# State scan of a Mamba layer: order of a broadcast and a sum on TensorE

## The edit

On TensorE, a turned scan whose next job is a broadcast scan no longer runs its sum behind its own slot; the broadcast scan's slot is filled first, and behind it come two sums. All sums remain, in the same order among themselves.

```diff
+                summed = 0
                 for j, (kind, n) in enumerate(jobs):
                     if kind == "out" and n == BATCH - 1:
-                        for last in range(SCANS - AHEAD, SCANS):
+                        for last in range(summed, SCANS):
                             accumulate(last)
                     free(j)
...
-                        if n >= AHEAD:
-                            accumulate(n - AHEAD)
+                        broadcast_next = turned(n) and jobs[j + 1][0] == "scan" and not turned(n + 1)
+                        while summed <= n - AHEAD and not broadcast_next:
+                            accumulate(summed)
+                            summed += 1
```

## What the kernel has to compute

```python
def step(s, inp):
    d_t, B_t, C_t, u_t = inp
    dA = jnp.exp(d_t[..., None] * A)
    dBu = d_t[..., None] * B_t[:, None, :] * u_t[..., None]
    s = s * dA + dBu
    y = jnp.einsum('bds,bs->bd', s, C_t)
    return (s, y)
```

## Where the time went without the edit

| | |
|---|---|
| median of 3 runs | 1937.74 us (1934.85 to 1940.5) |
| profiled execution | 1939.86 us, span 1937.9 us |
| mean granted TensorE clock | 0.922 |
| busy over the span: PE, DVE, ACT, POOL | 82%, 69%, 63%, 27% |
| stage of the scan, 136 to 548 us: PE, DVE, ACT, POOL busy | 358.37, 349.87, 331.12, 317.45 us of 412 us; granted clock 0.97 |

### Profiler output for the unedited kernel

How to read it: one execution, slowest core, us unless ns; L and a number is a source line. 1 busy time by engine, 2 the same in 40 slices (tenths; PEclk the granted TensorE clock), 3 DMA queues, 4 the chain that set the end, 5 groups by cost and what they waited for, 6 DMA issues and landing times. The chain is left out here.

```text
span 1937.9 us, 26971 instructions
## 1 busy us (share of the span) xinstructions
PE 1590.6 (82%) x9989; PEld 943.6 (49%) x10011; DVE 1345.4 (69%) x1684; ACT 1220.8 (63%) x2288; POOL 516.2 (27%) x364
## 2 busy tenths in 40 slices
PE   6968888898873178998678888888887769999997
PEld 3644444444433133994333333333332448888886
DVE  4768889898936742674678777787872368666665
ACT  5968889797821021453626667676776438888885
POOL 1017778787830057572000000000000000000000
PEclk9989999999985589999859999999999779999999
DMA  3136454555415011454461110101100033111101
GB/s 127 70 137 224 173 205 175 205 184 196 141 39 199 0 53 54 139 173 111 99 213 34 20 35 18 35 19 35 29 8 2 0 122 109 53 45 48 51 11 44
DMA packets 94371, 176.18 MB, mean 91 GB/s; under 512 B 15130, under 2 KB 51226, under 8 KB 92570
## 3 DMA queue, kind: packets, MB, share of 16 engines
q1 hardware_dynamic: 87586, 164.47, 26.4%
q0 software_dynamic: 6656, 10.00, 1.6%
HBM read 131.04 MB, written 42.89 MB: 90 GB/s over the span
## 5 line engine op out<-in xcount | busy, mean ns | idle before, releaser
L1758 ACT ACTIVATE attn_prob<-attn_p_s 128x512 f32<-128x512 f32 (+3 forms) x768 | 334.2, 489 | 178.6 <-PE attn_p_s L1626 104.8
L1822 DVE TENSOR_REDUCE attn_mx<-attn_p_m 128x2 f32<-128x1024 f32 (+2 forms) x320 | 345.6, 1114 | 81.4 <-PE attn_p_m L1654 41.2
L706 POOL TENSOR_TENSOR scan_hc<-scan_h,scan_c_bc 128x1024 f32<-128x1024 f32 x128 | 299.2, 2362 | 112.2 <-DVE scan_h L679 111.8
L679 DVE TENSOR_TENSOR_SCAN scan_h<-scan_decay,scan_p_b 128x1024 f32<-128x1024 f32 x128 | 284.3, 2269 | 3.6 <-POOL scan_hc L706 3.6
L585 PE MATMUL scan_p_y<-scan_hc,main_ident 128*128 128x512 f32 x512 | 253.3, 618 | 40.5 <-POOL scan_hc L706 29.9
L2161 DVE TENSOR_TENSOR experts_gl<-experts_g,experts_gh 128x1024 fp32r<-128x1024 f32 x128 | 156.5, 1223 | 102.7 <-ACT experts_gh L2139 102.7
L625 ACT ACTIVATE scan_dub_t<-scan_du_t,scan_b_t 128x128 f32<-128x128 f32 x640 | 195.2, 388 | 40.2 <-PE scan_p_b L552 40.1
L2135 ACT ACTIVATE experts_g<-experts_p_h,later_b 128x1024 f32<-128x1024 f32 x128 | 143.4, 1120 | 70.2 <-PE experts_p_h L2107 70.2
L1673 PE MATMUL attn_p_s<-attn_qs,attn_ks 51*128 51x512 bf16 (+3 forms) x768 | 131.3, 339 | 61.6 <-ACT attn_prob L1758 60.5
L1847 POOL DMA_DIRECT2D attn_qs<-attn_mt x64 | 35.8, 564 | 537.9 <-DVE attn_mt L1809 537.9
L1690 PE MATMUL attn_p_o<-attn_prob,attn_vp 128*9 128x512 f32 (+3 forms) x1536 | 162.4, 496 | 0.0
(11 more groups left out here) (295 smaller groups left out, 2933.0 us busy)
## 6 DMA issues: line engine op xcount, KB each, us to landing
scan_c_bc<-bc_scratch SPq DMA_DIRECT2D x128, 512.0 KB, 3.8
experts_share<-wt_scratch SPq DMA_DIRECT2D x32, 512.0 KB, 3.7
kx_scratch<-attn_parts SPq DMA_DIRECT2D x24, 256.0 KB, 4.9
qx_scratch<-attn_parts SPq DMA_DIRECT2D x24, 256.0 KB, 5.1
attn_ks<-kx_scratch SPq DMA_DIRECT2D x32, 192.0 KB, 4.0
attn_qs<-qx_scratch SPq DMA_DIRECT2D x64, 96.0 KB, 4.1
slots_scratch<-router_fill SPq DMA_DIRECT2D x4, 1320.0 KB, 11.0
experts_xr<-slots_scratch SPq DMA_DIRECT2D x16, 330.0 KB, 3.5
```

Source lines behind the costliest of these rows:

```text
L679: dve.tensor_tensor_scan(h[:, n % SLOTS], decay[:, n % DECAYS], p_b[:, slot], 0.0, ALU.mult, ALU.add).then_inc(s_scan, 1)
L706: pool.tensor_tensor(hc[:, n % SLOTS], h[:, n % SLOTS], c_bc[:, n % CRING], ALU.mult).then_inc(s_hc, 1)
L1758: act.activation(prob[:, n % RING, h, 0:CH - q0], p_s[:, e % 3, 0:CH - q0], ACT.Exp, scale=SCALE).then_inc(s_exp, 1)
L1822: dve.tensor_reduce(mx[:, c, :, pairs[0]:pairs[0] + n, qt:qt + 1], p_m[:, x, :, 0:n * wd].rearrange("p g (h w) -> p g h w", h=n), AX.X, AL ...
```

## Expected

VectorE was taken to set the state scan's pace. About 15 us from broadcast-slot waits plus 4 us behind projections, less 1.8, 1.2 and 1 us, gave near 16 us of gain: 1921.5 us, range 1915 to 1930 us.

## Timing with the edit

The edit saved 1.3% of the run time.

| | before | after |
|---|---|---|
| median | 1937.95 us (4 runs, 1934.85 to 1940.5) | 1912.63 us (4 runs, 1909.14 to 1917.71) |
| profiled execution | 1939.86 us, span 1937.9 us | 1909.14 us, span 1907.1 us |
| scan stage, from the first scan to the last residual | 412.71 us | 383.26 us |
| its mean granted clock | 0.97 | 0.98 |
| the rest of the span | 1525.2 us | 1523.9 us |

The ratio is 0.9872, with a 95% interval of 0.984 to 0.9904. The two profiled executions differ by more, 30.7 us, of which 29.4 us lie in the scan stage. The four times after stand at two levels: 1909.14 and 1909.19 us with a mean granted clock of 0.926 and 0.927 over the span, 1916.08 and 1917.71 us with 0.922 and 0.919; only the first of them was traced.

The account below looks back on a forecast made before the run.

Parts of the forecast that it names:

- regular groups, less ScalarE's pace: State scan: VectorE's 0.59 us idle per three-scan group goes, some 23 times; 1 us taken off for ScalarE's limited idle time.
- groups ahead of the three projections: Ahead of each projection, the 0.59 us saved is absorbed by a scan waiting for GpSimd: 3 times, 1.8 us taken off.
- longer waits: State scan: two or three longer VectorE waits for the broadcast slot each lose 0.6 us.
- behind three projections: Behind each projection, where turn and sum precede the broadcast, the 1.80 us wait falls by about 1.3 us: 4 us more.
- the later sum that ends a sequence: The sum ending a batch comes 0.4 us later for the vector step reading it: 3 times, 1.2 us taken off.
- The way to a slower time: TensorE stands at the broadcast's slot with a sum ready; some 40 swaps each delay work 0.3 us, giving about 1950 us.

## Looking back

### Why the prediction had the direction and the order's mechanism, left out the clock, and had too small a gain

The forecast was 1921.5 us, a gain of 16 us (its terms as written add up to 15.1 us). The median fell by 25.3 us, from 1937.95 to 1912.63 us. The main cause is the one forecast: TensorE fills the broadcast slot before the sum that waits for GpSimd, and VectorE, which sets the pace, no longer waits for it. That is 22.5 us of the 29.4 us by which the scan stage is shorter in the traces; with extra matmuls in TensorE's idle times in both kernels, the new order made the stage 21.6 us shorter, and the time 21.5 us (1933.86 against 1912.38 us, timed on two occasions; 18.4 us, give or take some 4, by the ratio of each to the kernel before beside it). The other 6.8 us are TensorE's clock, which the forecast left out.

| term | forecast | measured from start times |
|---|---|---|
| regular groups, less ScalarE's pace | 20 x 0.59 less 1 = 10.8 us | 21 groups, 12.3 us |
| groups ahead of the three projections | 3 x (0.59 - 0.59) = 0 | 3 x (0.68 - 0.66) = 0.1 us |
| longer waits | 2 or 3 x 0.6 = 1.5 us | 8 waits, 5.4 us |
| behind three projections | 4 us | 3 x 1.72 = 5.2 us |
| the later sum that ends a sequence | -1.2 us | 3 x -0.13 = -0.4 us |
| granted clock | none | 4 x 1.7 = 6.8 us |

The opening gave 0.15 us more. Point by point:

- **The clock was the step that failed.** The forecast took the stage's clock as given, a term of nothing; it was 6.8 us. The sign of it lay in a scan ahead of each projection, whose wait of 1.23 us the forecast took, as the row names it, for one on GpSimd. The row of the old kernel and the one of GpSimd beside it:

```profile
262.56 2.29 DVE L679 TENSOR_TENSOR_SCAN scan_h<-scan_decay,scan_p_b 128x1024 f32<-128x1024 f32 x1 [1.23 <-POOL scan_hc L706]
```

```profile
255.50 11.78 POOL L706 TENSOR_TENSOR scan_hc<-scan_h,scan_c_bc 128x1024 f32<-128x1024 f32 x5
```

  The scan needs the second of these five products, which was done at about 260.2 us; what ended at 262.47 us was TensorE's turn for this very scan (261.00 + 1.47 us), behind a sum of 3.29 us at half clock. At full clock the sum takes 1.98 and the turn 1.04 us. With the old order kept and the idle time ahead of that sum filled with matmuls, the sum took 1.98 us, this scan no longer waited, the interval from the product ahead of the projection to the one behind it fell from 14.9 to 13.26 us, and the kernel ran at 1933.86 instead of 1936.64 us (medians; by the ratio 0.9974 the gain was 5.0 us). The Trainium skill, "TensorE: Matmul & The Clock Gate", Part 1, says that the gate passes either half of the clock's pulses or all of them, and that one or two busy cores do not trip the current limit that it names as a third state. Every stretch of these traces, all of one core, is granted 0.5 or 1, in agreement; a value such as 0.91 is a mean over 3 us that hold both.
- **The saving ahead of each projection was rightly taken as lost.** The forecast said that a scan which waits for GpSimd absorbs it. With the change the product ahead of a projection follows the one before it 0.68 us sooner, but from the start of that product to the next one, across the projection, it takes 12.20 us. The old order with its idle time filled takes 13.26 us; less the 1.72 us saved behind the projection that is 11.54 us, so 0.66 us are lost again. GpSimd works there without a gap from 246.25 us on, and the sum of the first product after the gating step starts at 253.29 us, after 2.57 us of waiting for it. Behind that sum stands the turn, at full clock, and the scan waits for the turn again:

```profile
256.25 2.29 DVE L682 TENSOR_TENSOR_SCAN scan_h<-scan_decay,scan_p_b 128x1024 f32<-128x1024 f32 x1 [0.23 <-PE scan_p_b L552]
```

- **The saving per regular group was read 0.11 us too small.** The row says 0.59 us idle, the group fell from 8.36 to 7.66 us. An instruction that waited starts after the one before it has ended (0.59 us), one that was ready starts 0.08 us before that end (the product is 1.21 us long, yet followed after 1.11 us; 1.23 and 1.14 us before). The Trainium skill, "Perfetto Trace Analysis", section "Optimizing Scalar/DVE Operations", says that part of an instruction's profiled latency overlaps with the next one; the rows here agree.
- **ScalarE took more than 1 us back.** Some groups fell only to 7.79 to 7.96 us. In the first groups behind a projection ScalarE runs without a gap at that pace, by its timeline in the changed kernel:

```profile
270.35 2.44 ACT L628 ACTIVATE scan_dub_t<-scan_du_t,scan_b_t 128x128 f32<-128x128 f32 x8
272.68 2.18 ACT L617 ACTIVATE scan_decay<-mamba_delta,scan_a_neg 128x1024 f32<-128x1024 f32 x2
274.76 2.44 ACT L628 ACTIVATE scan_dub_t<-scan_du_t,scan_b_t 128x128 f32<-128x128 f32 x8
277.10 1.14 ACT L617 ACTIVATE scan_decay<-mamba_delta,scan_a_neg 128x1024 f32<-128x1024 f32 x1
278.14 2.43 ACT L628 ACTIVATE scan_dub_t<-scan_du_t,scan_b_t 128x128 f32<-128x128 f32 x8
```

  From 270.35 to 278.14 us is 7.79 us with no idle time. With the swap left out behind the projections, these groups took 7.67 us. The loss over the stage is about 2.4 us where the forecast took off 1 us; the 0.11 us more in each of 21 groups (2.3 us) pays for it, so the term as a whole was near.
- **The longer waits were counted badly.** There were eight, not two or three: four at the second broadcast product behind the middle of a sequence (3.28, of which 1.7 us were the clock, 1.60, 1.60 and 0.72 us), three of 1.16 us and one of 1.51 us. At seven of the eight places 0.61 to 0.70 us of wait remains after the change; the rest went. This is the largest error in the order's own gain, 3.9 us.
- **Behind a projection** the whole sum of 1.72 us went, where the forecast expected 1.3 us. With the swap made there alone, each projection gave 1.72 us and lost 0.69 us at the next group, which kept the old order.
- **The later sum** that ends a sequence delayed VectorE by 0.13 us, not 0.4 us: its wait for that sum, at the end of the first sequence, rose from 0.16 to 0.29 us.
- **The way to a slower time** that the forecast named, TensorE standing at the slot with a sum ready behind it, did not come: the sums follow at once in pairs, GpSimd waits for none of them in either trace, and VectorE's waits for sums rose only from 5.2 to 5.6 us, four each, of which 4.7 us stand at the end of the stage.

Whether the clock's part belongs to the new order is not shown. Two traces of the old kernel have the four stretches, two of the new have none; but the new order with extra matmuls in its idle times had one ahead of a projection (3.67 instead of 1.98 us for the sum). Why is open. In a kernel with the swap everywhere but behind the projections, the same 2.57 us of idle time was followed by half clock ahead of two projections and by full clock ahead of the other, so the length of the idle time does not settle it.

The Trainium skill, "TensorE: Matmul & The Clock Gate", Part 1, says that the window in which the chip watches TensorE is free-running, that is, not reset when a kernel starts; by that rule the same idle time can fall well or badly. No trace here can show the window itself.

### What to carry to other kernels

In an engine's fixed order, let what the pacing engine needs next, and whose own condition is met, go ahead of work that waits for a third engine; swap all such places, since work put off at one lands ahead of the next (1.72 us won and 0.69 us given back here). Count every wait of the kind separately by its start times, and check the releaser that a row names against the end of what it names: a wait of 1.23 us put down to GpSimd ended with TensorE's turn, behind a sum at half clock. Look at the clock in short windows around each longer idle time of TensorE, not at the mean of the stage: 0.97 hid four stretches that cost 1.7 us each.

### What the runs showed of the hardware

- Four half-clock stretches in a stage of 412.7 us came at the same four places in two traces of the same program, and cost 1.7 us each on the critical chain (sums of 3.29 and 3.08 us instead of 1.98 us).
- With eight full matmuls (128 rows, 512 columns) in TensorE's idle time of 2.2 us ahead of each projection, and five in the one in the middle of each sequence, the clock stayed full at all of these places; the stage was 5.6 us shorter, and one stretch came anew at its end. In the new order, ten matmuls of zeros over 32 rows ahead of each projection went with one of three sums at half clock (3.67 us), where the same order without them had none in two traces.
- The rest of the span, where the kernels are equal, took between 1521.8 and 1528.7 us in the traces, so a gain of 2.5 us in one stage (the swap behind the projections alone) was not to be seen in the time.
